# Token routing in two batches, with early scatters and three unread TensorE products

## The diff under test

Chunks 0 to 9 (`EARLY`) are routed as soon as the scan's last VectorE operation is done: expert, softmax weight, counts, slots and rows. Their scatters are issued in three parts (chunks 0-3, 4-7, 8-9), each when its rows are in place. Chunks 10 to 15 (`LATE`) are routed after the last logits: a late token takes what room is left in an expert's last early tile, and otherwise a new tile. The residual is added on VectorE instead of by an identity product on TensorE; the output product of the last group no longer waits for the centred values of the one before it. VectorE instead of ScalarE writes the rows of chunks 0 to 7. Before the last three scatters GpSimd sets a mark, at which TensorE runs three products of 128x512 that nobody reads. ScalarE has two more small table-dependent activations (square root and exponential for the early chunks), and a sigmoid on one column after them.

```diff
+EARLY = slice(0, 10)
+LATE = slice(10, TOK // D)
@@ TensorE
+            def token_rows(c, xc_bank, x_bank):
+                for k in range(4):
+                    tr(xc_bank[:, k * D:(k + 1) * D], xc[:, cols(4 * c + k, D)], C("ident"))
+                for k in range(4):
+                    last = tr(x_bank[:, k * D:(k + 1) * D], x[:, cols(4 * c + k, D)], C("ident"))
+                last.then_inc(tx_mm, 1)
...
             for half in range(2):
                 readout(T - 2, T - 2, half)
-            pe.wait_ge(slot_out, T - 7)
-            quad_logits(bank[2]).then_inc(end_mm, 1)
+            pe.wait_ge(st_ok, G2 * (T + 1))
+            token_rows(0, bank[5], bank[6])
+            pe.wait_ge(best_ok, 1)
+            count_chunks(EARLY, 0)
             for half in range(2):
                 readout(T - 1, T - 1, half)
+            pe.wait_ge(column_sb, 1)
+            prefix_chunks(EARLY, 0)
             pe.wait_ge(dlt_ok, 2 * T)
             quad_halves(a, bank[1]).then_inc(end_mm, 1)
...
+            quad_logits(bank[7]).then_inc(end_mm, 1)
+            pe.wait_ge(end_sb, 1)
+            quad_halves(b, bank[1]).then_inc(end_mm, 1)
+            quad_out(a, bank[3]).then_inc(end_mm, 1)
+            pe.wait_ge(rows_sb, 1)
+            token_rows(1, bank[5], bank[6])
             pe.wait_ge(end_sb, 4)
+            quad_out(b, bank[0], 1).then_inc(end_mm, 1)
+            pe.wait_ge(x2_ok, 1)
+            quad_centre(a, bank[3]).then_inc(end_mm, 1)
+            pe.wait_ge(x2_ok, 2)
+            quad_centre(b, bank[0]).then_inc(end_mm, 1)
...
+            end_logits(b, bank[1]).then_inc(r_mm, 1)
+            pe.wait_ge(rows_sb, 2)
+            token_rows(2, bank[5], bank[6])
+            token_rows(3, bank[7], bank[3])
+            pe.wait_ge(best_ok, 2)
+            count_chunks(LATE, 128)
+            pe.wait_ge(column_sb, 2)
+            prefix_chunks(LATE, 128)
+            pe.wait_ge(late_rows, 2)
+            pe.wait_ge(slot_ok, 2)
+            pe.wait_ge(near_end, 1)
+            keep_busy(3)
@@ ScalarE
+            act.wait_ge(slot_out, T - QS - 6)
+            deviations(EARLY)
             sq_out(T - 2, T - 2)
+            act.wait_ge(rt, 3)
+            af(eexp[:, EARLY, :], elog[:, EARLY, :], ACT.Exp).then_inc(rt_exp, 1)
+            af(table_of[:, :], C("eps"), ACT.Sigmoid)
+            sq_out(T - 1, T - 1)
...
             logits_out(b, bank[1]).then_inc(end_sb, 1)
...
+            act.wait_ge(tx_mm, 3)
+            for k in range(8, EARLY.stop):
+                scaled_row(k, bank[5], k - 8)
+            x_rows(2, bank[6]).then_inc(late_rows, 1)
+            act.wait_ge(end_sb, 8)
+            deviations(LATE)
+            act.wait_ge(rt, 6)
+            af(eexp[:, LATE, :], elog[:, LATE, :], ACT.Exp).then_inc(rt_exp, 1)
...
@@ GpSimd
+                scatter(k)
+            pool.wait_ge(rows_sb, 2)
+            for k in range(4, 8):
+                scatter(k)
+            pool.wait_ge(late_rows, 1)
+            for k in range(8, EARLY.stop):
+                scatter(k)
+            pool.wait_ge(slot_ok, 2)
+            pool.wait_ge(row_ok, 3)
+            pool.wait_ge(late_rows, 2)
+            for k in range(LATE.start, TT - 3):
+                scatter(k)
+            pool.memset(mark[:, :], 0.0).then_inc(near_end, 1)
+            for k in range(TT - 3, TT):
+                scatter(k)
@@ VectorE
+            dve.wait_ge(slot_out, T - QS - 6)
+            choose(EARLY)
+            v.tensor_copy(tok_row[:, :, 2 * D:2 * D + 1], C("tok_no").unsqueeze(2)).then_inc(row_ok, 1)
+            scale_logits(EARLY, 1)
+            column_out(EARLY, 1)
+            rows_out(0)
+            weights(EARLY, 1)
...
+            to_slots(EARLY, epos[:, EARLY, :])
...
+            add_output(NQ - 2, bank[3], 1)
+            add_output(NQ - 1, bank[0], 2)
+            rows_out(1)
...
+            dve.wait_ge(end_sb, 8)
+            choose(LATE)
+            scale_logits(LATE, 2)
+            column_out(LATE, 2)
...
+            link(v.tensor_tensor(over[:, :], totals, room[:, :], ALU.subtract))
...
+            link(v.tensor_tensor(fits[:, :, :], fits[:, :, :], next_free[:, :].unsqueeze(1).to_broadcast([128, n, E]), ALU.mult))
+            link(v.tensor_tensor(epos[:, LATE, :], epos[:, LATE, :], fits[:, :, :], ALU.add))
+            to_slots(LATE, epos[:, LATE, :])
+            weights(LATE, 2)
```

More of the change, by code:

```diff
@@ L179, in build @@
         tiles = sb("tiles", [128, E])
-        tend = sb("tend", [128, E])
+        tend = sb("tend", [128, 2, E])
+        next_free, room, past, over = (sb(n, [128, E]) for n in ("next_free", "room", "past", "over"))
+        fits = sb("fits", [128, TT - LATE.start, E])
+        tile_late = sb("tile_late", [128, SLT])
+        table_of = sb("table_of", [128, 1])
+        mark = sb("mark", [128, 1])
         tbase = sb("tbase", [128, E])
@@ L213, in build @@
             sem(n) for n in ("centre_ok", "slot_mm", "slot_out", "wsq_ok", "bo_ok", "own_sq"))
-        end_mm, end_sb, rows_ok = sem("end_mm"), sem("end_sb"), sem("rows_ok")
+        near_end = sem("near_end")
+        end_mm, end_sb, rows_sb, late_rows, x2_ok = (sem(n) for n in ("end_mm", "end_sb", "rows_sb", "late_rows", "x2_ok"))
         std_ok, rstd_ok = sem("std_ok"), sem("rstd_ok")
-        r_mm, rt, rt_exp, best_ok, count_mm, slot_ok, tx_mm, tx_sb, row_ok = (
-            sem(n) for n in ("r_mm", "rt", "rt_exp", "best_ok", "count_mm", "slot_ok", "tx_mm", "tx_sb", "row_ok"))
+        r_mm, rt, rt_exp, best_ok, count_mm, slot_ok, tx_mm, row_ok = (
+            sem(n) for n in ("r_mm", "rt", "rt_exp", "best_ok", "count_mm", "slot_ok", "tx_mm", "row_ok"))
         column_mm, column_sb, table_ok = sem("column_mm"), sem("column_sb"), sem("table_ok")
@@ L514, in quad_x, with quad_out @@
                 mm(to[:, QC], C("ident"), x[:, bass.ds(QT * q, QT)], start=True, stop=False)
-            def quad_out(q, to):
-                return mm(to[:, QC], cst[0:G2 * N_ST, COL["wout"][0]:COL["wout"][1]], boT[:, :], start=False, stop=True)
+            def quad_out(q, to, k=0, onto_x=False):
+                return mm(to[:, QC], cst[0:G2 * N_ST, COL["wout"][0]:COL["wout"][1]], boT[:, k, :], start=not onto_x, stop=True)
             def quad_centre(q, to):
@@ L547, in quad_slot @@
                     quad_x(i - 2, bank[2])
-                    last = quad_out(i - 2, bank[2])
+                    last = quad_out(i - 2, bank[2], onto_x=True)
                 last.then_inc(slot_mm, 1)
@@ L592, in _, with end_logits, count_chunks, prefix_chunks @@
             a, b = NQ - 2, NQ - 1
+            def token_rows(c, xc_bank, x_bank):
[4 more added lines that the diff above has]
+                last.then_inc(tx_mm, 1)
+            def end_logits(q, to):
+                for k in range(2):
+                    o = LG + k * (E + 1)
+                    mm(to[:, o:o + E], xc[:, cols(2 * q + k, D)], C("wr"), start=True, stop=True)
+                    last = mm(to[:, o + E:o + E + 1], xn[:, cols(2 * q + k, D)], C("mean")[:, 0:1], start=True, stop=True)
+                return last
+            def count_chunks(r, at):
+                n = (r.stop - r.start) * E
+                best = eeq[:, r, :].rearrange("p t e -> p (t e)")
+                mm(bank[0][0:n, 0:1], best, C("ones")[:, 0:1], start=True, stop=True).then_inc(column_mm, 1)
+                mm(bank[4][:, at:at + n], C("before"), best, start=True, stop=False)
+            def prefix_chunks(r, at):
+                n = (r.stop - r.start) * E
+                of_all = counts[0:n, 0:1].to_broadcast([n, 128])
+                mm(bank[4][:, at:at + n], of_all, chunks_below[0:n, :, :].rearrange("p t e -> p (t e)")[:, 0:n],
+                   start=False, stop=True)
+                mm(bank[4][:, at + n:at + n + E], of_all, same_expert[0:n, :], start=True, stop=True).then_inc(count_mm, 1)
             for half in range(2):
                 readout(T - 2, T - 2, half)
-            pe.wait_ge(slot_out, T - 7)
-            quad_logits(bank[2]).then_inc(end_mm, 1)
+            pe.wait_ge(st_ok, G2 * (T + 1))
+            token_rows(0, bank[5], bank[6])
+            pe.wait_ge(best_ok, 1)
+            count_chunks(EARLY, 0)
             for half in range(2):
                 readout(T - 1, T - 1, half)
+            pe.wait_ge(column_sb, 1)
+            prefix_chunks(EARLY, 0)
             pe.wait_ge(dlt_ok, 2 * T)
             quad_halves(a, bank[1]).then_inc(end_mm, 1)
-            pe.wait_ge(end_sb, 1)
+            pe.wait_ge(slot_out, T - 7)
             pe.wait_ge(sq_sb, T)
@@ L618, in _ @@
             pe.wait_ge(end_sb, 6)
[L619 to L650, removed]
@@ L859, in _, with end_centre_out, deviations, scaled_row @@
             a, b = NQ - 2, NQ - 1
+            def end_centre_out(q, frm):
+                nc.scalar.copy(xc[:, q * QT:(q + 1) * QT], frm[:, QC])
+                return af(xn[:, q * QT:(q + 1) * QT], frm[:, QC], ACT.Square)
+            def deviations(r):
```

(146 more changed lines are left out.)

64 lines of the change are left out of this document (12 added, 52 removed).

## The program it belongs to

```python
x = x + cross_attention(_layernorm(x), ctx_1024, ...)
x = x + recurrent_cell(_layernorm(x), ...)      # a scan over steps; each step depends on the last
x = x + ffn(_layernorm(x), ...)                 # a mixture of 8 experts, one per token:

router_probs = softmax(x @ Wr)                  # 8 logits a token
expert_idx = argmax(router_probs)
p_max = max(router_probs)
out = p_max * (gelu(x @ W1[expert_idx] + b1) @ W2[expert_idx] + b2)
```

## Where the time went without the edit

| | |
|---|---|
| median of 3 runs | 753.32 us |
| the profiled execution, own time / span | 753.8 / 751.8 us |
| mean granted TensorE clock | 0.963 |
| busy: PE, PEld, DVE, ACT, POOL | 87, 71, 75, 57, 69% |
| chain that ended last, by engine | PE 41%, DVE 35%, issue 13%, POOL 3% |
| of it on the line of the scatters (L1050) | 2% |

### Profiler output for the unedited kernel

How to read it: one execution, slowest core, us unless ns; L and a number is a source line. 1 busy time by engine, 2 the same in 40 slices (tenths; PEclk the granted TensorE clock), 3 DMA queues, 4 the chain that set the end, 5 groups by cost and what they waited for, 6 DMA issues and landing times.

```text
span 751.8 us, 17134 instructions
## 1 busy us (share of the span) xinstructions
PE 651.7 (87%) x5721; PEld 530.4 (71%) x5721; DVE 567.3 (75%) x962; ACT 427.9 (57%) x1110; POOL 522.0 (69%) x428
## 2 busy tenths in 40 slices
PE   7699999999999979777788888888989899850996
PEld 5367777776776747467778787888878888740986
DVE  3567777777777734899999999999999999130674
ACT  3577777777777724545444555545555544350663
POOL 1288777877787722478898888888888888326344
PEclk9999999999999989999999999999999999955999
DMA  8122233222233490000000000000000000333331
GB/s 178 38 51 53 53 53 54 52 54 54 53 53 56 99 155 18 1 0 1 1 1 1 1 3 0 1 0 0 0 0 0 0 0 0 113 133 105 93 94 43
DMA packets 44556, 31.28 MB, mean 42 GB/s; under 512 B 14400, under 2 KB 42624, under 8 KB 44144
## 3 DMA queue, kind: packets, MB, share of 16 engines
q1 hardware_dynamic: 43024, 27.29, 17.9%
q0 software_dynamic: 1504, 3.62, 1.4%
HBM read 22.70 MB, written 8.20 MB: 41 GB/s over the span
## 4 chain that ended last, share of the span: by engine, by line
PE 41%; DVE 35%; issue 13%; POOL 3%; DVEq 2%; ACT 2%; DMA 1%; POOLq 0%; SPq 0%; ACTq 0%
DVE P L1260 10%; DVE pair L1277 9%; DVE pair L1286 8%; PE bank L409 7%; PE pair L398 5%; PE bank L386 5%; PE bank L425 5%; PE bank L370 4%; PE bank L427 3%; DVE S L1267 3%; POOL sorted_dram L1050 2%; DVE dlt L1272 2%; PE pair L471 2%; DVEq L1373 1%; PE bank L374 1%
## 5 line engine op out<-in xcount | busy, mean ns | idle before, releaser
L492 PE MATMUL bank<-P,cst 128*128 128x128 f32 x1024 | 146.5, 288 | 43.9 <-DVE P L1260 43.9
L492 PEld LDWEIGHTS bank<-P,cst 128*128 128x128 f32 x1024 | 125.6, 193 | 61.0 <-DVE P L1260 58.0
L1002 POOL TENSOR_TENSOR A<-S,now 128x1024 f32<-128x1024 f32 x64 | 122.3, 1912 | 56.4 <-DVE S L1267 38.1
L1011 POOL TENSOR_TENSOR QP<-S,now 128x1024 f32<-128x1024 f32 x64 | 150.1, 2366 | 1.3 <-PE bank L558 0.8
L721 ACT ACTIVATE rowf<-pair,nmx 128x257 f32<-128x257 f32 x256 | 118.0, 474 | 24.9 <-DVE nmx L1094 24.9
L940 POOL TENSOR_TENSOR rowf<-rowf,rinv 128x1028 f32<-128x1028 f32 x64 | 121.6, 1900 | 2.5 <-DVE rinv L1110 2.5
L788 ACT ACTIVATE pair<-pair 128x1024 f32<-128x1024 f32 x64 | 64.5, 1008 | 99.5 <-DVE pair L1286 97.0
L558 PE MATMUL bank<-QP,cst 128*128 128x128 f32 x1024 | 120.3, 273 | 0.4 <-POOL QP L1011 0.3
L1094 DVE TENSOR_REDUCE nmx<-pair 128x2 f32<-128x514 f32 x128 | 82.7, 688 | 47.3 <-PE pair L398 47.2
L558 PEld LDWEIGHTS bank<-QP,cst 128*128 128x128 f32 x1024 | 117.3, 188 | 0.9 <-issue 0.5
L1267 DVE SCALAR_TENSOR_TENSOR S<-pair,wown,SP 128x1024 f32<-128x1024 f32 x64 | 82.0, 1281 | 2.9 <-ACT pair L788 1.1
(11 more groups left out here) (205 smaller groups left out, 1066.4 us busy)
## 6 DMA issues: line engine op xcount, KB each, us to landing
ctxr<-in_ctxT_dram SPq DMA_DIRECT2D x64, 129.0 KB, 2.8
vlast<-sorted_dram SPq DMA_DIRECT2D x64, 64.0 KB, 2.9
sorted_in<-sorted_dram SPq DMA_DIRECT2D x23, 129.0 KB, 2.1
sorted_dram<-cst SPq DMA_DIRECT2D x2, 1472.0 KB, 16.1
S<-in_w_dram SPq DMA_DIRECT2D x1, 2048.0 KB, 7.9
xcn<-in_w_dram SPq DMA_DIRECT2D x1, 2048.0 KB, 8.0
out_dram<-cst SPq DMA_DIRECT2D x1, 1472.0 KB, 15.7
cst<-in_cst_dram SPq DMA_DIRECT2D x1, 1343.0 KB, 12.3
```

Source lines behind the costliest of these rows:

```text
L492: last = mm(part, C("minus"), P1[:, g, :, m:m + 4], start=(m == 0), stop=(m == N_ST - 4))
L1002: pool.tensor_tensor(A[:, g, :, :], S[:, pos % 2, g, :, :], now[:, pos % 2, g, :].unsqueeze(2).to_broadcast([128, N_ST, N_ST]), ALU.mult). ...
L1011: pool.tensor_tensor(QP[:, pos % 2, g, :, :], S[:, (pos + 1) % 2, g, :, :], now[:, pos % 2, 2:3, :].to_broadcast([128, N_ST, N_ST]), ALU.m ...
```

## Expected

A serial stretch was taken as bound first by the last logits, then by GpSimd's scatter queue. From 753.3 us, 11 us for tiles read sooner and 1 us for the clock gave 741.3 us, range 737 to 746.

## Timing with the edit

Faster: a run takes 1.4% less time than it did.

| | before | changed |
|---|---|---|
| median | 754.7 us (4 runs, 753.19 to 756.16) | 743.83 us (4 runs, 738.82 to 746.85) |
| profiled execution, own time / span | 753.8 / 751.8 us | 746.85 / 744.6 us |
| mean granted clock | 0.963 | 0.961 |

The ratio of changed to before is 0.9856, 95% interval 0.9815 to 0.9897: 10.9 us faster by the medians.

A forecast was written before the change was run, and what follows sets the result against it.

The forecast's parts named there:

- ten scatters left the last queue: GpSimd's queue of sixteen scatters before the expert network: ten fewer at 1.30 us each, 13.0 us out of it.
- fitted ahead of the late ones: Early scatters on GpSimd: slots of chunks 0-9 ready near 653 us, so the ten run before the six late scatters.
- the last logits 0 to 3 us later: End of scan: sixteen transposes before the late count, eight before the last output product, and early slots delay logits 0-3 us.
- late scatters 2 us later: Late routing: the six late scatters start near 673 us, 2 us later than the first did, and end near 681.
- the early routing wait for the read-out: End of scan: early routing, about 6 us long, starts when the scan ends and waits for one TensorE read-out.
- A longer chain of slots, a wait for ScalarE and rows that are mostly written: Late routing: four more operations, about 1.2 us, scaling waits for ScalarE's rows; the former 5 us wait for rows mostly goes.
- The clock term: Start of the tiles: three unread TensorE products raise the clock; a high clock gives about 2 us, 1 us counted.
- The other side: Slower only if work before the last logits and in late routing delays late scatters over 13 us; chance 0.03 slower.

## Looking back

### Why the range held, and where the point was 2.5 us low

The forecast was 741.3 us (737 to 746) from 753.3, a gain of 12.0 us; measured were 743.83 us against 754.7, a gain of 10.9 us and a ratio of 0.9856 (0.9815 to 0.9897). Of the 2.5 us by which the point was low, 1.4 are the kernel before, whose median with one more run is 754.7, and 1.1 the gain.

**The main cause: ten scatters left the last queue.** The forecast counted ten times 1.30 us = 13.0 us out of a queue that nothing overlapped before, with the first tile waiting for its last scatter. That is what happened. With every other part of the change kept and only these ten put back behind the late routing (the choice of experts and slots for the last six chunks), the kernel took 755.99 us, against 743.95 for the changed kernel beside it and 755.07 for the kernel before: 12.0 us for their place, and nothing gained by the rest. They fitted ahead of the late ones, as forecast: the tenth was issued at 671.65 us and the next at 677.10.

**The step that failed in size: "the last logits 0 to 3 us later", and with it late scatters 2 us later.** The profiled executions are measured from the scan's end, the end of the scan's last VectorE operation. Behind it the last logits came at 23.01 us instead of 17.85, 5.2 us later, and the six late scatters 3.8 us later instead of 2 (5.6 and 4.6 in a second trace of the same kernel). The forecast looked for the cost behind the scan's last read-out, in the transposes and the early slots. It had the early routing wait for the read-out, and not the read-out for the early routing. But TensorE was told to count the early chunks before the last read-out, and so it waited for VectorE's choice: the read-out started 4.43 us behind the scan's end, not 2.50, and took 5.41 us instead of 3.85 at a clock that fell, during it, to the 1.2 GHz level. With only the count moved behind the read-out, the read-out started at 2.50 us and took 3.86 at a clock of 1.00, and the last logits came at 20.43 us: half of the 5.2. The other half is the added work behind the read-out, 2.6 us by that trace, within what the forecast allowed. How the 5.2 us part is less sure than that the read-out was late: the trace without the unread products, with the count still ahead of the read-out, had its last logits at 20.23 us by a higher clock alone. The time of the whole kernel moved by 1.3 us by the medians (742.62 against 743.95) and not at all by the ratios to before (0.9844 and 0.9842).

**Behind the last logits the change did better than forecast.** A longer chain of slots, a wait for ScalarE and rows that are mostly written were forecast to leave the late scatters 2 us later in all. The slots did come 8.7 us behind the last logits instead of 6.1, with a wait of 3.06 us for ScalarE's square root in between. But the scatters then waited only 1.3 us longer, and not 5.2. From the last logits to the first late scatter it was 9.97 us, against 11.31 before, which takes 1.3 us back from the 5.2. VectorE took the late count out only behind the wait for ScalarE, 1.8 us after it was ready; no run moved that.

**Why the choice was late.** Its first comparison, 128x80 elements, lasted 2.36 us beside a GpSimd multiplication of 2.36 us that had started 0.1 us ahead; the like operation without GpSimd work beside it lasts 0.23 us. Held back until that multiplication was over, it took 0.57 us, and then ended behind the next, shorter one. The Trainium skill, "SBUF — State Buffer", section "Who interferes with whom", says that a VectorE instruction with two inputs in SBUF contends with a GpSimd instruction that reads SBUF, and that the one that comes second blocks until the first ends. By that rule the comparison, with both inputs in SBUF, would be the blocked one; the traces agree, with 2.36 us beside the multiplication and 0.57 us behind it. The run in which it was held back is a single one. The forecast costed the early routing from rows of the routing before, which ran with GpSimd idle.

**The clock term: 1 us counted, none found.** The forecast gave half of 2 us to the three unread products. Behind them the clock was 1.00 at the first tile, at 687 to 690 us, but from 690 to 693 it was 0.53. The tiles took 56.2 us from the first transpose to the end, as before the change. Without the products they took 56.6 us, within the 55.9 to 57.3 us of the five traces with them, and the kernel took 742.81 us against 743.95.

**What the two errors came to, and where luck helped.** In the trace they add up to 2.8 us (1.8 for the later scatters, 1 for the clock), and the range left 4.7 us above the point. From the scan's end to the end of the kernel the profiled execution is 9.3 us shorter (100.5 us against 109.8), and the medians show 10.9. The two profiled executions of the changed kernel were the longest of their sets, and what the shorter ones did differently was not traced. So that the gain came within 1.1 us of its forecast, with an error of 2.8 us in its terms, is in part luck. The changed kernel's times spread over 8 us (738.8 to 746.9). Part of that lies before the change acts: the scan ended between 640.4 and 644.9 us in the six traces of the changed kernel and its variants. Part lies just behind the scan: with the same read-out, late and slow, the last logits came 20.2 us behind the scan's end in a trace where the clock was 1.00 until 17.8 us behind it, and 23.0 and 23.4 us in the two of the changed kernel, where it was down at 0.50 by 16 us. Which of these an execution gets wasn't forecast, and what decides it stays open.

**The other side.** The forecast named as the way to a slower kernel that the work put ahead of the last logits and in the late routing delays the late scatters by over 13 us. The delay was real, but 3.8 to 4.6 us.

### What to carry to other kernels

Where a serial queue of equal transfers stands between two stages, price one of them and count how many can be issued before the last input is known: here ten at 1.3 us paid 12.0 us by their place, though the last input itself came 5 us later. Before placing a small dependent product ahead of a large ready one on TensorE, look at when its input comes in the company it will have, not at its duration in a quiet stretch; behind the read-out the same product kept nothing waiting there. Here a burst of unread products moved a low-clock stretch and did not remove it; which of the two it does is read from the length of the whole stage. And before one trace's difference is given to an edit, ask how far two traces of the same order lie apart at the same place: here 2.8 us, as much as the edit seemed to give.

### What the runs showed of the hardware that was not expected

- A VectorE operation whose like takes 0.23 us showed as 2.36 us of busy time beside a GpSimd multiplication. A duration in the profile can hold a wait: the sign was that both ended together, and that the operation shrank to 0.57 us when it was held until the multiplication was over.
- The granted clock fell to 0.50 during a read-out that was itself without a gap (650 to 652 us in the profiled execution of the changed kernel, TensorE busy for 2.00 of 2.00 us), behind an idle time of 1.68 us. It stayed at 0.50 from 660 to 667 us with TensorE busy for all 7 us, and was 1.00 from 655 to 660 us in another trace with TensorE busy for 4.13 of 5 us. A busy engine was no sign of a high clock in this stretch.
- Two executions with the same work in the same order stood at a different clock 16 us behind the scan's end, 0.50 in one and 1.00 in the other. In both TensorE had been busy for 1.02 of the 2 us from 12 to 14 us behind the scan's end and for all of the next 2. What decided it stays open.
